# A transformer layer with two inner blocks: first norm on VectorE, packed constants, a later context, a spread reciprocal, moved rotations and one shared last tile

## What was changed

1. First stage: the norm (subtract, multiply) goes from GpSimd to VectorE, TensorE's value matmuls come four steps after the transposes instead of one, and the fill of ones goes to GpSimd. Some thirty small constant transfers become six: two packed matrices, one table of parameters, cosO, sinO and qks, of which `mats` is loaded right after the first x tile.
2. Outer attention: the context runs three steps behind the scores, except at the end of a block of 16, where two are done in one step; it waits for the eviction per bank. The reciprocal's three activations come at steps 4, 6 and 8 of a block, the scaling at 11 instead of 7, and the eviction ahead of the projection's work on VectorE.
3. Output projection: x tiles have four buffers instead of three.
4. Value phase: the norm's matmul comes one step later. Local attention: the projection is cut in two parts, with the norm's matmul between them and the rotation's behind.
5. Feed-forward: the 42 columns of a and the 42 of g share one last weight tile (g in rows 64 to 127 of the result); its Gelu and product work on 64 partitions, and the unused rows of h2 are zeroed once per layer.

```diff
@@ first stage
+            e.dma_start(mats, dconst["mats"]).then_inc(*idl.up("idb", by=16))
             sp_x_tile(e, 1)
-            e.dma_start(idb, dconst["idb"]).then_inc(*idl.up("idb", by=16))
+            sp_x_tile(e, 2)
             e.dma_start(b_rep, dw["bv_rep"]).then_inc(*bvr.up("bv", by=16))
-            sp_x_tile(e, 2)
-            for nm, sb in CONSTS[1:]:
-                e.dma_start(sb, dconst[nm]).then_inc(*cst.up(nm, by=16))
...
+            e.dma_start(par, dw["par"]).then_inc(*cst.up("par", by=16))
+            e.dma_start(cosO, dconst["cosO"]).then_inc(*cst.up("cos", by=16))
+            e.dma_start(sinO, dconst["sinO"]).then_inc(*cst.up("sin", by=16))
+            sp_x_tile(e, 3)
+            e.dma_start(matsf, dconst["matsf"]).then_inc(*cst.up("matsf", by=16))
+            e.dma_start(qks, dw["qks_rep"]).then_inc(*cst.up("all", by=16))
-            for t in range(3, NT):
+            for t in range(4, NT):
                 sp_x_tile(e, t)
...
+                if 1 <= t <= NT:
+                    dve_ln1_apply(e, t - 1)
+                if t >= 5:
...
+                    dve_v_evict(e, t - 5)
...
+        def dve_ln1_apply(e, t):
+            e.wait_ge(*rrs.at(0, t))
+            if t >= 2:
+                e.wait_ge(*h_tp.at(t - 2))
+            e.tensor_scalar(h1[t % 2], xt[t % 3], bnm[:, t % 2, 0:1], rstd[:, t % 2:t % 2 + 1],
+                            ALU.subtract, ALU.mult).then_inc(*h_rdy.up(t))
...
-                if t >= 1:
-                    e.wait_ge(*hT_ev.at(t - 1))
-                    pe_v(e, t - 1)
+                if t >= 4:
+                    e.wait_ge(*hT_ev.at(t - 4))
+                    pe_v(e, t - 4)
@@ outer attention
-            if kc == 0 and (g or s):
-                e.wait_ge(*cx_ev.at(*(g, s - 1) if s else (g - 1, 3)))
             for h in range(2):
+                if kc == 0 and (g or s):
+                    e.wait_ge(*cx_ev.at(*((g, s - 1) if s else (g - 1, 3)), h))
...
-                    if n >= 2:
-                        pe_ctx(e, g, n - 2)
-                    elif g >= 1:
-                        pe_ctx(e, g - 1, n + 62)
+                    r = n % 16
+                    behind = (3, 2) if r == 1 else () if r == 2 else (3,)
+                    for d in behind:
+                        if n >= d:
+                            pe_ctx(e, g, n - d)
+                        elif g >= 1:
+                            pe_ctx(e, g - 1, n - d + 64)
...
-                    if n % 16 == 4 and (g or n >= 16):
-                        act_recip(e, *(g, n // 16 - 1) if n >= 16 else (g - 1, 3))
+                    if n % 16 in (4, 6, 8) and (g or n >= 16):
+                        act_recip(e, *((g, n // 16 - 1) if n >= 16 else (g - 1, 3)), n % 16 // 2 - 2)
...
-                    if n % 16 == 7 and (g or n >= 16):
+                    if n % 16 == 11 and (g or n >= 16):
                         dve_ctx_scale(e, *(g, n // 16 - 1) if n >= 16 else (g - 1, 3))
@@ output projection
+            if t >= 4:
+                e.wait_ge(*x1_st[t % 4].at(t - 4))
+                e.wait_ge(*h0_rdy.at(t - 4))
+            e.dma_start(XT[t % 4], x_d[t * 128:(t + 1) * 128, :]).then_inc(*xo_ld[t % 4].up(t, by=16))
@@ value phase
-            for i in range(10):
+            for i in range(11):
+                if i >= 3:
+                    pe_qi_norm(e, l, 0, i - 3)
...
-                if i >= 2:
+                if 2 <= i <= 9:
                     pe_qi_rot(e, l, 0, i - 2)
-                if i >= 2:
-                    pe_qi_norm(e, l, 0, i - 2)
@@ local attention
-                        if not odd and i >= 1:
-                            pe_qi_rot(e, l, p + 1, i - 1)
+                        if i < 8:
+                            pe_qi_proj(e, l, p + 1, i, 4 * odd, 4 * odd + 2)
                         if odd and i >= 1:
                             pe_qi_norm(e, l, p + 1, i - 1)
                         if i < 8:
-                            pe_qi_proj(e, l, p + 1, i, 4 * odd, 4 * odd + 4)
+                            pe_qi_proj(e, l, p + 1, i, 4 * odd + 2, 4 * odd + 4)
+                        if not odd and i >= 1:
+                            pe_qi_rot(e, l, p + 1, i - 1)
@@ feed-forward
-                    for i, f in ((0, f_a), (1, f_g)):
+                    for i, f in ((0, f_a), (1, f_g))[:1 if u == NU - 1 else 2]:
...
+                        e.wait_ge(*f_a.at(l, ms, u, hf))
+                        e.activation(gg[hf][0:64, :], SC[0][64:128, hf * 512:(hf + 1) * 512], AF.Gelu,
+                                     bias=b1g_sb[64:128, l, u:u + 1]).then_inc(*f_gl.up(l, ms, u, hf))
...
+                e.memset(h2[:, NU - 1, :], 0.0).then_inc(*h2_z.up(l))
```

More of the change, by code:

```diff
@@ L20 @@
 NU = 22
+W1_TILES = 2 * NU - 1
 def _outer_rope_tables():
@@ L89, in host_constants @@
     c["skb"] = both(sk).astype(BF)
[L90 to L95, removed]
+    c["mats"] = np.concatenate([np.eye(128), _two_heads(R_O.T), _two_heads(_rot_half_mat().T),
+                                _two_heads(np.ones((64, 64))), np.full((128, 128), 1.0 / DM)],
+                               1).astype(BF)
+    c["matsf"] = np.concatenate([np.eye(128), np.roll(np.eye(128), 64, axis=1)], 1).astype(np.float32)
     return c
@@ L122, in host_weights @@
     o["wo_i"] = np.ascontiguousarray(w["L0_ffn_wo"].reshape(2, 4, 128, 1024))
-    o["lng_dm"] = np.ascontiguousarray(w["L0_ffn_ln_g"].reshape(2, 8, 128).transpose(0, 2, 1))
-    o["lnb_dm"] = np.ascontiguousarray(w["L0_ffn_ln_b"].reshape(2, 8, 128).transpose(0, 2, 1))
     w1 = w["L0_ffn_w1"]
-    w1a = np.zeros((2, 1024, NU * 128), np.float32); w1a[:, :, :HID] = w1[:, :, :HID]
-    w1g = np.zeros((2, 1024, NU * 128), np.float32); w1g[:, :, :HID] = w1[:, :, HID:]
     def ut(M):
[L130 to L133, removed]
+        t = M.reshape(2, 8, 128, -1, 128)
+        return np.ascontiguousarray(t.transpose(0, 3, 2, 1, 4).reshape(2, -1, 128, 1024))
+    full = (NU - 1) * 128
+    last = np.zeros((2, 1024, 128), np.float32)
+    last[:, :, :HID - full] = w1[:, :, full:HID]
+    last[:, :, 64:64 + HID - full] = w1[:, :, HID + full:]
+    o["w1a_t"] = ut(w1[:, :, :full])
+    o["w1g_t"] = ut(w1[:, :, HID:HID + full])
+    o["w1l_t"] = ut(last)
     b1 = w["L0_ffn_b1"]
     b1a = np.zeros((2, NU * 128), np.float32); b1a[:, :HID] = b1[:, :HID]
-    b1g = np.zeros((2, NU * 128), np.float32); b1g[:, :HID] = b1[:, HID:]
-    o["b1a_dm"] = np.ascontiguousarray(b1a.reshape(2, NU, 128).transpose(0, 2, 1))
-    o["b1g_dm"] = np.ascontiguousarray(b1g.reshape(2, NU, 128).transpose(0, 2, 1))
+    b1g = np.zeros((2, NU * 128), np.float32); b1g[:, :full] = b1[:, HID:HID + full]
+    b1g[:, full + 64:full + 64 + HID - full] = b1[:, HID + full:]
     w2p = np.zeros((2, NU * 128, 1024), np.float32)
@@ L142, in host_weights @@
     o["w2_t"] = np.ascontiguousarray(t.transpose(0, 3, 2, 1, 4).reshape(2, 8, 128, NU * 128))
-    o["b2_dm"] = np.ascontiguousarray(w["L0_ffn_b2"].reshape(2, 8, 128).transpose(0, 2, 1))
-    two = lambda a: np.ascontiguousarray(np.concatenate([a, a], 1).reshape(2, 128, 1))
-    halves = lambda a: np.concatenate([a[:, 32:], a[:, :32]], 1)
+    cols = lambda v: v.reshape(v.shape[0], -1, 128).transpose(2, 0, 1).reshape(128, -1)
+    two = lambda v: np.concatenate([v, v], 1).T
+    halves = lambda v: np.concatenate([v[:, 32:], v[:, :32]], 1)
     qs, ks = w["L0_ffn_q_scale"], w["L0_ffn_k_scale"]
[L148 to L151, removed]
+    o["par"] = np.ascontiguousarray(np.concatenate(
+        [cols(w["L0_attn_bq"][None]), cols(w["L0_attn_bk"][None]), cols(b1a), cols(b1g),
+         cols(w["L0_ffn_b2"]), cols(w["L0_ffn_ln_g"]), cols(w["L0_ffn_ln_b"]),
+         two(qs), two(halves(qs)), two(ks), two(halves(ks))], 1))
     o["qks_rep"] = np.ascontiguousarray(np.broadcast_to(
@@ L200, in build_program @@
         "wq_t": (8, 128, 1024), "wk_t": (8, 128, 1024), "wv_r": (8, 128, 1024),
-        "wo_r": (8, 128, 1024), "bq_dm": (128, 8), "bk_dm": (128, 8),
-        "bv_rep": (128, 1024), "bo_rep": (128, 1024),
+        "wo_r": (8, 128, 1024), "par": (128, 160), "bv_rep": (128, 1024), "bo_rep": (128, 1024),
         "wqkv_qk": (2, 8, 128, 1024), "wv_i": (2, 8, 128, 512),
[L204 to L208, removed]
+        "wo_i": (2, 4, 128, 1024), "w1a_t": (2, NU - 1, 128, 1024),
+        "w1g_t": (2, NU - 1, 128, 1024), "w1l_t": (2, 1, 128, 1024),
+        "w2_t": (2, 8, 128, NU * 128),
         "qks_rep": (128, 256),
@@ L233, in build_program @@
         BANK = [t[:, h * 512:(h + 1) * 512] for t in (SC[0], SC[1], CX, FL) for h in range(2)]
[L236 to L245, removed]
+        mats = SB("mats", [128, 640], BF16); matsf = SB("matsf", [128, 256], F32)
+        idb, R_OT, R_IT, hsum, mean = [mats[:, i * 128:(i + 1) * 128] for i in range(5)]
+        idf, swap = matsf[:, 0:128], matsf[:, 128:256]
+        par = SB("params", [128, 160], F32)
+        bq_sb, bk_sb = par[:, 0:8], par[:, 8:16]
```

(182 more changed lines are left out.)

50 lines of the change are left out of this document (17 added, 33 removed).

## The computation

```python
x = x + attn(layernorm(x))                 # 16 heads of 64, 3D rope, full softmax over 2048
h0 = layernorm(x);  y = h0
for l in range(2):
    h = shift_token(y)                     # second half of the channels one token later
    q, k, v = split(h @ wqkv[l])           # 8 heads of 64
    q, k = l2norm(q) * qs[l], l2norm(k) * ks[l]
    q, k = rotary_xpos(q, k)
    y = y + local_attention(q, k, v) @ wo[l]      # windows of 512, one window back, causal
    h = layernorm(shift_token(y)) * lg[l] + lb[l]
    a, g = split(h @ w1[l] + b1[l])        # 1024 -> 2 x 2730
    y = y + (a * gelu(g)) @ w2[l] + b2[l]
x = x + y
```

## The kernel as it stood

| what | value |
|---|---|
| time, median of 3 | 2606.53 us (2605.73 to 2611.33) |
| profiled execution, its own time | 2613.78 us |
| its span, slowest core (7) | 2612.2 us |
| spans of the 8 cores | 2590.8 to 2612.2 us, granted clock 0.940 to 0.949 |
| busy: TensorE, ScalarE, VectorE, GpSimd | 2186.6, 1189.3, 969.3, 833.0 us |

### One profiled run, no edit

The page is one execution under the profiler, slowest core; times in us unless marked ns, Lnnn a source line. Parts: engine busy times, 40 slices in busy tenths (PEclk is TensorE's granted clock), DMA queues, the critical chain, the costliest instruction groups (busy, mean ns, idle before and its releaser), DMA issues.

```text
span 2612.2 us, 32153 instructions; the slowest of 8 cores (2590.8 to 2612.2 us)
## 1 busy us (share of the span) xinstructions
PE 2186.6 (84%) x10000; PEld 872.2 (33%) x10000; DVE 969.3 (37%) x1416; ACT 1189.3 (46%) x1460; POOL 833.0 (32%) x1008
## 2 busy tenths in 40 slices
PE   4888888888887776668699999997666699999995
PEld 1322222222222332223244444442222244444443
DVE  3543434444321654555422222214555522222213
ACT  1159888988897224666332111103667423111100
POOL 4542222222211535555511431124556611221100
PEclk8889999999999998889799999999999899999996
DMA  6230000000011520002344445440002154545446
GB/s 145 57 65 9 4 6 9 9 1 1 1 57 23 169 71 9 9 5 37 58 68 61 76 74 78 91 71 9 9 5 37 23 87 59 78 72 76 67 80 233
DMA packets 62369, 136.81 MB, mean 52 GB/s; under 512 B 10112, under 2 KB 12544, under 8 KB 62208
## 3 DMA queue, kind: packets, MB, share of 16 engines
q0 software_dynamic: 44928, 86.00, 22.2%
q1 hardware_dynamic: 17280, 48.75, 5.9%
HBM read 203.93 MB, written 16.78 MB: 84 GB/s over the span
## 4 chain that ended last, share of the span: by engine, by line
PE 64%; ACT 9%; issue 8%; DVE 7%; DMA 6%; POOL 3%; SPq 1%; DVEq 0%; ACTq 0%; POOLq 0%
PE SC L1480 21%; PE CX L679 7%; PE CX L1542 6%; PE FL L1542 6%; PE SC L665 5%; PE FL L565 4%; PE FL L985 4%; ACT E L713 3%; PE SC L949 2%; DMA x1s<-xt 2%; DMA out<-xr 2%; PE SC L492 1%; PE CX L1158 1%; PE FL L1212 1%; ACT Ei L1133 1%
## 5 line engine op out<-in xcount | busy, mean ns | idle before, releaser
L1480 PE MATMUL SC<-hn,w 128*128 128x512 bf16 x2816 | 630.7, 387 | 49.8 <-ACT hn L1394 18.3
L713 ACT ACTIVATE E<-SC,negB 128x1024 bf16<-128x1024 f32 x512 | 544.5, 1118 | 67.5 <-PE SC L665 65.1
L1480 PEld LDWEIGHTS SC<-hn,w 128*128 128x128 bf16 x2816 | 279.1, 99 | 400.9 <-issue 92.1
L679 PE MATMUL CX<-E,va 128*128 128x512 bf16 x1024 | 314.1, 389 | 34.6 <-DVE CB L743 33.8
L1493 ACT ACTIVATE gg<-SC,b1g_sb 128x512 bf16<-128x512 f32 x176 | 120.7, 687 | 472.9 <-PE SC L1480 472.8
L1507 DVE SCALAR_TENSOR_TENSOR h<-SC,b1a_sb,gg 128x512 bf16<-128x512 f32 x176 | 132.0, 751 | 506.9 <-ACT gg L1493 506.9
L665 PE MATMUL SC<-qT,kT 64*128 64x512 bf16 x1024 | 205.2, 395 | 51.3 <-ACT E L713 47.7
L1133 ACT ACTIVATE Ei<-SC,negBi 128x1024 bf16<-128x1024 f32 x144 | 155.1, 1086 | 105.2 <-PE SC L1122 104.9
L565 PE MATMUL FL<-hT,wqk 128*128 128x512 bf16 x512 | 181.6, 392 | 1.4 <-DVE qmax L621 1.2
L1450 POOL DMA_DIRECT2D w<-w1g_t x88 | 46.7, 530 | 395.4 <-PE SC L1480 395.4
L601 POOL TENSOR_TENSOR sq<-qraw 128x512 bf16<-128x512 bf16 x64 | 66.3, 1038 | 306.8 <-DVE qraw L576 306.8
(11 more groups left out here) (139 smaller groups left out, 2604.4 us busy)
## 6 DMA issues: line engine op xcount, KB each, us to landing
w<-w1a_t POOLq DMA_DIRECT2D x88, 256.0 KB, 5.2
w<-w1g_t POOLq DMA_DIRECT2D x88, 256.0 KB, 4.1
w<-w_t POOLq DMA_DIRECT2D x64, 352.0 KB, 5.6
xt<-x SPq DMA_DIRECT2D x32, 512.0 KB, 4.6
x1s<-xt SPq DMA_DIRECT2D x16, 512.0 KB, 5.5
xr<-x1s SPq DMA_DIRECT2D x16, 512.0 KB, 5.5
out<-xr SPq DMA_DIRECT2D x16, 512.0 KB, 6.2
wqi<-wqkv_qk POOLq DMA_DIRECT2D x16, 256.0 KB, 4.5
```

The lines of the kernel that those rows point to most:

```text
L679: m = e.matmul(CX[:, h * 512:(h + 1) * 512], v_ones(va, kc, g, h), E[n % 4][:, h * 512:(h + 1) * 512], start=kc == 0, stop=kc == 15)
L713: e.activation(E[n % 4], SC[n % 2], AF.Exp, bias=negB[:, g % 2:g % 2 + 1], scale=0.125).then_inc(*ex.up(g, n))
L1480: m = e.matmul(ps, w1[slot][:, c * 128:(c + 1) * 128], hn[:, c, hf * 512:(hf + 1) * 512], start=c == 0, stop=c == 7)
```

## On the chip

Faster: a run takes 3.3% less time than it did.

The changed kernel takes 0.9673 of the time before (95% interval 0.9649 to 0.9697). It took 2521.74 and 2524.61 us, against 2605.73 to 2611.33 us before: about 85 us less. The forecast was 2480 us in a range of 2440 to 2530 us.

The account below looks back on a forecast made before the run. The prediction saw a TensorE bound alternating with dependency waits, mostly waits where the change acts. Terms of 33, 35, 8, 52 and 14 us sum to 142 us (2465 us); less about a tenth, 2480 us, range 2440 to 2530 us.

Parts of the forecast that it names:

- First stage, forecast 33 us shorter: First stage (to 158 us): late x tile 3 and 51.4 us norm wait both go; stage ends near 125, 33 us saved.
- Norm on VectorE at about 1.3 us: First stage: VectorE does the norm in about 1.3 us, twice its 0.68 us for 512 columns, against 3.8 on GpSimd.
- Outer attention, forecast 35 us: Outer attention (158 to 838 us): eviction wait nearly vanishes, spread reciprocal shortens TensorE's stalls, ScalarE stays floor; 35 us saved.
- Output projection, forecast 8 us: Output projection: a fourth buffer breaks the store-then-load chain; 8 us saved.
- Value phase, forecast 6 us per layer: Projection phase ahead of the inner attention: 6 us saved per layer, part of a 52 us term.
- Local attention, forecast 20 us per layer: Inner attention: rotation and norm matmuls wait 65.4 and 50.7 us for VectorE; 20 us saved per layer.
- this second wait: Inner attention, in the slower case: norms wait longer; no separate size given.
- Feed-forward, forecast 14 us: Feed-forward: one of 44 tiles goes, four times, all on TensorE's path; 14 us saved.
- a tenth for second waits: Whole kernel: about a tenth off the 142 us, for second waits and lower granted clock where TensorE gets busier.
- The strongest way forecast to the other side: First two stages: VectorE becomes late; inner-attention norms wait longer, clock falls; savings eaten, 2615 us; chance of slower 0.02.

## Afterwards

### Why the prediction was right in its range and wrong in its first term

The main cause of the outcome: the changed kernel is 85 us faster chiefly because the outer attention no longer stops at each block of 16 steps, for the eviction of its context above all. The stage went from 677.5 to 619.4 us, a gain of 58 us, while the first stage lost 27. With the later context alone, on the kernel before, TensorE's wait for the eviction fell from 33.8 to 1.0 us, the stage took 637.7 us and the kernel 2565 to 2583 us. With the spread reciprocal alone the stage took 656.8 us on the die with the full clock, and the kernel 2582 to 2601 us. The rest came from the local attention (28 us), the feed-forward (13) and the output projection (10).

Point by point:

- **First stage, forecast 33 us shorter (the step that failed).** The forecast let two things go: the late load of x tile 3 behind some thirty constant transfers, and TensorE's 51.4 us of waiting for GpSimd's norm. It then added up TensorE's work, put the norm at 1.3 us on VectorE, and took the stage to be TensorE's. It did not ask what stands behind the norm in VectorE's list. In the changed kernel the norm of tile t-1 is followed in the same step by the eviction of value product t-5, and TensorE begins that product only after transposing tile t-1. So statistics, norm, transposes, products and eviction run in a row, and the stage became 27 us longer (157.3 to 184.3). TensorE waited 79.8 us for the norm instead of 51.4. With the evictions (and VectorE's part of the first pair) one step later, and TensorE's list unchanged, the stage took 126.6 us: the forecast of 125 us was the time of a kernel without this circle.

  The loads gave less than it might seem: with the packed loads and the lists of before the stage took 150.0 us, 7.3 less. Tile 3 was issued 21.4 us earlier in the changed kernel and could be read 11.0 us earlier.

  TensorE's stops also lowered its clock. Its stretch from 43 us to the stage's end had a mean granted clock of 0.85 with the circle and 1.00 without, and 16 value products took 5.23 us behind a wait of 4.49 us where they took 3.62 us in the kernel with the later evictions. The Trainium skill, "TensorE: Matmul & The Clock Gate", section "Part 1: The HAM clock gate", says that "the default state is throttled, and activity releases the throttle"; by that rule a stop is paid a second time in slower products, and this case's trace agrees (without 40.6 us of the waits the busy time was 16.5 us less).
- **Norm on VectorE at about 1.3 us.** It took 0.81 us in the median, and 0.93 us in the mean from 43 us on, where GpSimd took 3.78. The estimate doubled the 0.68 us of a statistics instruction of 512 columns. The Trainium skill, "VectorE: DVE Perf Modes", section "The perf-mode tier table", gives a tensor_scalar on float32 in SBUF twice the rate; this trace agrees (1024 columns in 0.81 us, where the statistics take 0.68 for 512). The instruction was never the trouble.
- **Outer attention, forecast 35 us, measured 58.** The mechanism was right, the size too small. The forecast took ScalarE as a floor at 603 us busy, and then allowed for less than half of the 77 us above it. It measured 619.4 us with 592 us of ScalarE's busy time: the exponentials' wait for scores fell from 65.1 to 19.6 us. The later context alone gave 39.8 us, already more than the whole term, and the reciprocal about 20. The clock did not fall with the denser work, as the forecast allowed for: in this stage the granted clock rose from 0.97 to 1.00.
- **Output projection, forecast 8 us:** 9.6 measured, from the fourth buffer; it was not run alone.
- **Value phase, forecast 6 us per layer:** nothing (62.4 and 62.2 to 62.1 and 62.4). The edit moves the norm's matmul from the end of one pass to the head of the next, and that is the same place in TensorE's list. The same holds of ScalarE's part of the norm. Both lists are those of before, instruction for instruction, although the change describes the matmul as one step later.
- **Local attention, forecast 20 us per layer:** 13.4 and 14.3. The half projection ahead of the rotation shortened its wait from 65.4 to 17.6 us, but the norm's matmul, which now has less ahead of it, waits 79.4 us instead of 70.1. The forecast named this second wait and put no separate price on it. The edit was not run alone, so that it shortened the stage is shown only by these waits and by the stage's length in the kernels with it (193.7 to 195.0 us) and without it (208.0 to 209.2).
- **Feed-forward, forecast 14 us:** 3.1, 3.7, 2.8 and 3.6 us, together 13.2. One tile of 44, as computed; it was not run alone either.

The sum forecast 142 us, less a tenth for second waits. It missed by 60 us in the first stage and by 24 in the local attention and value phases. The outer stage gave 23 us more than forecast, and the allowance was 16; some 5 us came from stages that the forecast left out. So the measured time stands within the range, on its high side, and that it does is partly luck: misses of both signs offset each other.

The strongest way forecast to the other side was that VectorE becomes the late engine in the first two stages, norms wait longer in the inner attention, and the clock falls. In the first stage VectorE did become the one waited for, at a net cost of 27 us, by the order of its list and not by load (it was busy 65.6 of 141 us). The norms did wait longer in the inner attention (79.4 against 70.1 us). In the outer stage it was the other way round: the wait for VectorE's eviction went away, and the clock rose.

### What to carry to other kernels

When work moves to another engine, its duration is the smaller question. Write down, for one step of each list, what the engine waits for right behind the moved instruction, and follow that wait through the other engine; if it comes back to the moved instruction, the engines take turns, and one more step of distance in one list can remove it (184.3 to 126.6 us here, with no buffer added). An edit between the end of one pass of a loop and the head of the next may be no edit at all: compare the lists, not the code. And where two engines are near balance, stops of 1 to 2 us once per block add up: here 29 waits for an eviction, 33.8 us in all, gave back 39.8 us, and spreading three activations of ScalarE that had stood together, in each of 31 blocks, about 20.

### What the runs showed of the hardware

- Stops cost TensorE more than their length: 249 value products were 73.0 us busy (mean 457 ns) in the changed kernel, where TensorE waits up to 4.5 us for each norm, and 256 of them 60.2 us (391 ns) in the same kernel with the evictions one step later, at mean granted clocks of 0.85 and 1.00. Their groups in the first stage from 43 us on, the changed kernel first:

```profile
L471 PE MATMUL SC<-wvo,hT 128*128 128x512 bf16 x249 | 73.0, 457 | 1.0 <-issue 0.9
```

```profile
L471 PE MATMUL SC<-wvo,hT 128*128 128x512 bf16 x256 | 60.2, 391 | 0.0
```

- The row norm of 128x1024 float32 to bf16 took 3.78 us on GpSimd and 0.81 us on VectorE, a ratio of 4.7.
- Data issued 21.4 us earlier came 11.0 us earlier (x tile 3: issued at 14.55 instead of 35.90 us, readable at 29.53 instead of 40.49). The DMA engines' busy share in the first 43 us was 0.86 before and 0.87 after.
